# A transformer layer in fp32: z enters the down product by transposes, its half-filled tile is packed, and scales become stationary operands

### What does this kernel compute?

```python
# token stage: h = emb[ids] + 0.1 * sum over domains of (base W_exp[d]^T W_proj[d]^T) * (dom == d)
# attention layer on layernorm(h), 4 x 512 tokens, HID 256, INTER 704:
    x = x + gmix * local + (1.0 - gmix) * attn          # this x is "z" in the kernel
    h2 = rmsnorm(x, norm2_w)
    ffn = jnp.einsum('bti,oi->bto', jax.nn.silu(jnp.einsum('bth,ih->bti', h2, w1))
                     * jnp.einsum('bth,ih->bti', h2, w2), w3)
    return x + ffn
# h = h + that;  then h = h + ffn2(layernorm(h)): 256 -> 1024, a piecewise-linear gelu, -> 256, rounded to 1/256
```

### What does the change do?

- z enters first: a new call z_in writes z into the PSUM tiles of the down product as transposes (with is_transpose), four for each half of a chunk, before the products, which all accumulate onto it. The fp32 products with the identity at the end of each token tile are gone.
- The sixth tile of the activations, 64 rows high, gets the low part of those rows in its partitions 64 to 127. w_3 has its last 64 rows twice, so two products of 128 rows take the place of three of 64.
- The scale of z is given to TensorE as the stationary operand, one column per token tile broadcast with step 0, and transposed against the identity. The diagonal on DVE (z_diagonal) is gone.
- The domain numbers are kept as 4 columns of bf16 per chunk and broadcast with step 0 in the same way; the copy on DVE writes 128 x 4 elements where it wrote 128 x 512.
- The order of the calls is dealt anew in the queues of POOL, ACT, DVE and PE.

```diff
@@ gpsimd, order
             pool.wait_ge(ld_ids, 16)
+            gather(0)
             gather_doms(0)
-            gather(0)
             gather(1)
@@ vector
             def doms(c):
                 dve.wait_ge(got_doms[c], 16 * TT)
-                if c >= 2:
-
-                    dve.wait_ge(rdenT_ps, 2 * BEFORE[c] + 2)
-                nc.vector.tensor_copy(A[c].dom_cols[:, :, :], dom_all[:, c * TT:(c + 1) * TT].unsqueeze(2).broadcast_to([P, TT, P])
-                                      ).then_inc(dom_cols_ok, 1)
+                nc.vector.tensor_copy(dom_cols[:, c, :], dom_all[:, c * TT:(c + 1) * TT]).then_inc(dom_cols_ok, 1)
...
-            def z_diagonal(c):
-                dve.wait_ge(rz_ok, c + 1)
-                nc.vector.tensor_tensor(F[c].diag, idents[:, :].unsqueeze(1).broadcast_to([P, TT, P]),
-                                        msz[:, c % 2, 1, :].unsqueeze(2).broadcast_to([P, TT, P]), ALU.mult).then_inc(diag_ok, 1)
...
             def act3_split(c, j):
-                w = P if j < UP - 1 else INTER_TAIL
                 dve.wait_ge(act3_hi_ok, UP * c + j + 1)
-                nc.vector.tensor_tensor(F[c].act3_lo[0:w, j, :], F[c].act3[0:w, j, :], as32(F[c].act3_hi[0:w, j, :]), ALU.subtract
-                                        ).then_inc(act3_lo_ok, 1)
+                if j < UP - 1:
+                    nc.vector.tensor_tensor(F[c].act3_lo[:, j, :], F[c].act3[:, j, :], as32(F[c].act3_hi[:, j, :]), ALU.subtract
+                                            ).then_inc(act3_lo_ok, 1)
+                else:
+
+                    w = INTER_TAIL
+                    nc.vector.tensor_tensor(F[c].act3_hi[w:2 * w, j, :], F[c].act3[0:w, j, :], as32(F[c].act3_hi[0:w, j, :]), ALU.subtract
+                                            ).then_inc(act3_lo_ok, 1)
@@ tensor
-                    mm = nc.tensor.matmul(APS[c][2][:, t * P:(t + 1) * P], A[c].dom_cols[:, t, :], ident16[:, :], start=True, stop=True)
+                    mm = nc.tensor.matmul(APS[c][2][:, t * P:(t + 1) * P], dom_cols[:, c, t:t + 1].broadcast_to([P, P]), ident16[:, :], start=True, stop=True)
...
             def z_scale(c):
-                pe.wait_ge(diag_ok, c + 1)
+                pe.wait_ge(rz_ok, c + 1)
                 if c in (1, 2):
                     pe.wait_ge(xq_ok, KF * c)
                     pe.wait_ge(seg_ok, KF * c)
-                nc.tensor.matmul(FPS[c][3][:, :], ones[:, :], F[c].diag.rearrange("p t n -> p (t n)"), start=True, stop=True
-                                 ).then_inc(rz_ps, 1)
+                for t in range(TT):
+                    tr = nc.tensor.transpose(FPS[c][3][:, t * P:(t + 1) * P], msz[:, c % 2, 1, t:t + 1].broadcast_to([P, P]), idents[:, :])
+                tr.then_inc(rz_ps, 1)
...
+            def z_in(c, i):
+
+                pe.wait_ge(act3_ok, UP * c + UP - 1)
+                for t in range(2):
+                    for m in range(KD):
+                        nc.tensor.matmul(FPS[c][2 + i][:, t * D + m * P:t * D + (m + 1) * P], Z[c][:, m, (2 * i + t) * P:(2 * i + t + 1) * P],
+                                         idents[:, :], start=(t == 0 and m == 0), stop=False, is_transpose=True, skip_group_check=True)
+
             def down(c, i):
                 for t in (2 * i, 2 * i + 1):
                     ps = FPS[c][2 + i]
                     c0 = (t % 2) * D
                     for j in range(UP):
-                        w = P if j < UP - 1 else INTER_TAIL
                         if t == 0 and j == 0:
                             pe.wait_ge(act3_lo_ok, UP * c + UP - 1)
                         if t == 0 and j == UP - 1:
                             pe.wait_ge(act3_lo_ok, UP * c + UP)
-                        hi, lo = (x[0:w, j, t * P:(t + 1) * P] for x in (F[c].act3_hi, F[c].act3_lo))
-                        nc.tensor.matmul(ps[:, c0:c0 + D], hi, w3_lo[0:w, j, :], start=(j == 0), stop=False)
-                        nc.tensor.matmul(ps[:, c0:c0 + D], lo, w3_hi[0:w, j, :], start=False, stop=False)
-                        nc.tensor.matmul(ps[:, c0:c0 + D], hi, w3_hi[0:w, j, :], start=False, stop=False)
-                    for m in range(KD):
-                        mm = nc.tensor.matmul(ps[:, c0 + m * P:c0 + (m + 1) * P], Z[c][:, m, t * P:(t + 1) * P], idents[:, :],
-                                              start=False, stop=(m == KD - 1))
+                        cols = slice(t * P, (t + 1) * P)
+                        parts = ((F[c].act3_hi, w3_lo), (F[c].act3_lo, w3_hi), (F[c].act3_hi, w3_hi)) if j < UP - 1 else \
+                            ((F[c].act3_hi, w3_lo), (F[c].act3_hi, w3_hi))
+                        for p, (x, w) in enumerate(parts):
+                            mm = nc.tensor.matmul(ps[:, c0:c0 + D], x[:, j, cols], w[:, j, :], start=False,
+                                                  stop=(j == UP - 1 and p == 1), skip_group_check=True)
                     if t % 2:
                         mm.then_inc(ffn_ps, 1)
@@ tensor, order at the start
             pe.wait_ge(ident16_ok, 1)
-            domains(0)
             token_in(0, 0)
             token_in(0, 1)
             pe.wait_ge(exp_lo_ok, 1)
             expand(0, 0)
+            domains(0)
             expand(0, 1)
@@ host
-        "w_3": rows(a["L0_attn_w3"].T),
+
+        "w_3": rows(np.concatenate([a["L0_attn_w3"], a["L0_attn_w3"][:, -INTER_TAIL:]], axis=1).T),
```

More of the change, by code:

```diff
@@ L666, in _ @@
             widen(1)
+            mix_tanh(0, 0)
             f1_high_part()
@@ L721, in _ @@
             gelu_left(0, 0)
+            segment_number(0, 1)
             quantised(0, 1)
             gelu_right(0, 0)
-            segment_number(0, 1)
+            gelu_left(0, 1)
+            gelu_right(0, 1)
             segment_number(0, 2)
             quantised(0, 2)
+            widen(2)
+            segment_number(0, 3)
+            quantised(0, 3)
             local_out(2, 0)
[L728 to L732, removed]
             local_out(2, 1)
-            gate_tanh(2, 0)
-            gate_tanh(2, 1)
             gelu_left(0, 2)
             gelu_right(0, 2)
+            gate_tanh(2, 0)
+            quantised(0, 4)
+            gate_tanh(2, 1)
+            segment_number(0, 4)
+            attn_out(2, 0)
             gelu_left(0, 3)
             gelu_right(0, 3)
-            segment_number(0, 4)
-            attn_out(2, 0)
-            quantised(0, 4)
             z_square(1, 0)
             attn_out(2, 1)
+            z_square(1, 1)
             gelu_left(0, 4)
             gelu_right(0, 4)
+            segment_number(0, 5)
+            mix_tanh(2, 0)
+            segment_number(0, 6)
+            gelu_left(0, 5)
+            gelu_right(0, 5)
             quantised(0, 5)
             quantised(0, 6)
[L749 to L753, removed]
+            quantised(0, 7)
+            mix_tanh(2, 1)
             segment_number(0, 7)
-            quantised(0, 7)
-            mix_tanh(2, 0)
-            mix_tanh(2, 1)
+            gelu_left(0, 6)
             z_mean(1)
-            gelu_left(0, 6)
             gelu_right(0, 6)
+            token_in(3, 0)
+            token_in(3, 1)
             gelu_left(0, 7)
             gelu_right(0, 7)
-            token_in(3, 0)
-            token_in(3, 1)
             domain_rows(3)
@@ L896, in _ @@
             gelu_right(2, 4)
-            quantised(2, 5)
+            quantised(2, 4)
             segment_number(2, 5)
-            segment_number(2, 6)
             gelu_left(2, 5)
             gelu_right(2, 5)
+            quantised(2, 5)
+            quantised(2, 6)
+            segment_number(2, 6)
+            quantised(2, 7)
+            segment_number(2, 7)
+            n_in(3, 0)
+            n_in(3, 1)
             gelu_left(2, 6)
             gelu_right(2, 6)
[L904 to L908, removed]
             gelu_left(2, 7)
@@ L1354, in _ @@
             key_scans(0, 0)
-            key_scans(0, 1)
+            conv_tap(0, 3, 1)
+            key_value(0, 0)
+            queries(0, 0)
             token_norm(1, 0)
             token_norm(1, 1)
-            queries(0, 0)
+            conv_silu(0, 0)
+            conv_silu(0, 1)
+            key_scans(0, 1)
+            query_keys(0, 0)
             queries(0, 1)
-            query_keys(0, 0)
             query_keys(0, 1)
-            halo_save(0)
-            keep_ks(0)
+            conv_split(0, 0)
             norm_split(1, 0)
             norm_split(1, 1)
-            conv_silu(0, 0)
-            conv_silu(0, 1)
-            key_value(0, 0)
+            conv_first(1, 0)
+            low_part(wpw_lo, wpw_raw, wpw_hi, pw_hi_ok, pw_lo_ok)
+            halo_save(0)
+            halo_save(1)
+            conv_first(1, 1)
+            conv_tap(1, 1, 0)
+            keep_ks(0)
+            conv_tap(1, 1, 1)
             denominators(0)
-            conv_split(0, 0)
+            inverse_denominators(0)
+            value_scans(0, 0)
+            token_y(0, 0)
             key_value(0, 1)
```

(162 more changed lines are left out.)

491 lines of the change are left out of this document (227 added, 264 removed).

### Where does the old version spend its time?

How to read it: one execution, slowest core, us unless ns; L and a number is a source line. 1 busy time by engine, 2 the same in 40 slices (tenths; PEclk the granted TensorE clock), 3 DMA queues, 4 the chain that set the end, 5 groups by cost and what they waited for, 6 DMA issues and landing times.

```text
span 414.5 us, 5220 instructions
## 1 busy us (share of the span) xinstructions
PE 379.7 (92%) x1840; PEld 296.9 (72%) x1840; DVE 344.0 (83%) x647; ACT 218.4 (53%) x354; POOL 53.2 (13%) x51
## 2 busy tenths in 40 slices
PE   0484969999999899999999999999999999999994
PEld 0363767655678788766887888875788887888883
DVE  2189897999998889999987789998866547899996
ACT  3134455573343449686342459853434149948850
POOL 6721271000102710000001010000001000010000
PEclk9996968999999999999999999999999999999999
DMA  2394010002000100000010000000010000000002
GB/s 72 95 365 170 0 51 0 2 0 102 2 0 2 38 14 1 0 2 0 0 53 0 2 0 2 0 3 0 0 51 2 2 0 1 2 0 1 2 1 101
DMA packets 4905, 11.77 MB, mean 28 GB/s; under 512 B 1552, under 2 KB 1936, under 8 KB 4496
## 3 DMA queue, kind: packets, MB, share of 16 engines
q1 hardware_dynamic: 3600, 9.34, 6.0%
q0 software_dynamic: 1280, 2.11, 1.8%
HBM read 9.35 MB, written 2.10 MB: 28 GB/s over the span
## 4 chain that ended last, share of the span: by engine, by line
PE 80%; DVE 8%; POOL 4%; ACT 3%; issue 2%; DMA 1%; ACTq 0%; DVEq 0%
PE pf L1894 18%; PE pa L1894 14%; PE pf L2064 10%; PE pa L1986 5%; PE pa L1887 5%; PE pa L2064 3%; PE pf L2040 3%; PE pa L1900 2%; PE pf L2041 2%; PE pf L2042 2%; PE pf L2044 2%; PE pf L1887 2%; POOL rs L407 2%; PE pa L1927 2%; PE pa L1959 2%
## 5 line engine op out<-in xcount | busy, mean ns | idle before, releaser
L2064 PE MATMUL pf<-wf,ring 128*128 128x256 f32 x192 | 44.0, 380 | 0.0
L2064 PEld LDWEIGHTS pf<-wf,ring 128*128 128x128 f32 x192 | 36.1, 190 | 6.3 <-issue 1.3
L413 POOL TENSOR_TENSOR msz<-msz,vecs 128x4 f32<-128x4 f32 x4 | 5.4, 1352 | 158.9 <-ACT msz L539 158.9
L556 ACT ACTIVATE sact<-pf 128x512 f32<-128x512 f32 (+1 forms) x18 | 10.7, 597 | 27.6 <-PE pf L1894 27.6
L2040 PE MATMUL pf<-w_lo,ring_r 128*128 128x256 f32 x72 | 22.8, 316 | 1.1 <-DVE ring_r L1205 1.0
L1894 PE MATMUL pf<-fx_hi,wup_lo 128*128 128x512 f32 x66 | 21.3, 404 | 0.2 <-DVE ring L1199 0.2
L1894 PE MATMUL pf<-fx_hi,wup_hi 128*128 128x512 f32 x66 | 20.8, 395 | 0.0
L1894 PE MATMUL pf<-fx_lo,wup_hi 128*128 128x512 f32 x66 | 20.7, 395 | 0.0
L572 ACT ACTIVATE ring_i<-pf,b 128x512 int32<-128x512 f32 x24 | 16.2, 684 | 7.9 <-PE pf L1894 7.1
L2041 PE MATMUL pf<-w_hi,ring_r 128*128 128x256 f32 x72 | 20.2, 280 | 0.0
L2042 PE MATMUL pf<-w_hi,ring_r 128*128 128x256 f32 x72 | 20.1, 279 | 0.0
(11 more groups left out here) (309 smaller groups left out, 1083.7 us busy)
## 6 DMA issues: line engine op xcount, KB each, us to landing
out<-resid SPq DMA_DIRECT2D x8, 256.0 KB, 2.0
wup_lo_raw<-w_up SPq DMA_DIRECT2D x1, 1408.0 KB, 8.5
wf_lo_raw<-w_f SPq DMA_DIRECT2D x1, 1024.0 KB, 11.9
wf<-w_f SPq DMA_DIRECT2D x1, 1024.0 KB, 4.8
wqkv_lo_raw<-w_qkv SPq DMA_DIRECT2D x1, 768.0 KB, 4.3
w_lo_raw<-w SPq DMA_DIRECT2D x1, 768.0 KB, 10.0
wmix<-w_mix SPq DMA_DIRECT2D x1, 512.0 KB, 5.6
wexp_lo_raw<-w_exp SPq DMA_DIRECT2D x1, 256.0 KB, 2.7
```

Source lines behind the costliest of these rows:

```text
L2064: mm = nc.tensor.matmul(FPS[c][t // 2][:, (t % 2) * D:(t % 2 + 1) * D], F[c].hq[:, g % 4, t * P:(t + 1) * P], wf2[:, g, :], start=(g == 0 ...
```

### What were the times without the change?

| what | before |
|---|---|
| time, median of 3 (all) | 417.75 us (418.32, 417.75, 415.5) |
| the profiled execution: its time, its span | 416.58 us, 414.5 us |
| PE busy | 379.7 us (92%), 1840 products |
| PE weight loads busy | 296.9 us (72%) |
| DVE busy | 344.0 us (83%), 647 instructions |
| ACT busy | 218.4 us (53%) |
| POOL busy | 53.2 us (13%) |
| chain that ended last | PE 80%, DVE 8%, POOL 4%, ACT 3% |
| longest waits of PE | 9.5 us for the first domain columns, 4.4 us for the first embedding rows |

### What happened to the run time?

The edit saved 4.0% of the run time.

The changed kernel took 401.56 us (median of four, 400.93 to 402.28) against 417.19 us before (415.5 to 418.32): a ratio of 0.9596, 95% interval 0.9569 to 0.9623, or 15.6 us less.

What follows compares the result with a forecast made beforehand. TensorE was taken as the limit where the change acts, with DVE close behind. From 417.75 us, 11 us off the 12.3 relieved there and 3 us at the start gave about 404 us, 8 chances in 10 between 398 and 410.

Steps and rivals of the forecast that it cites:

- 3 us at the start: Start: embedding rows fetched ahead of domain numbers; of TensorE's 4.44 us idle for those rows, 3 us counted as gained.
- A token tile goes from 2.97 to 2.04 us, 14.9 us in all: Down product: a tile becomes 17 full products of 0.12 us, 0.93 us less, 14.9 us over 16 tiles.
- z comes back for 4.6 us: TensorE: 32 transposes cost 3.8 us, plus some 0.1 us change-over for each of eight groups, 4.6 us in all.
- z_scale saves 2.0 us: TensorE: each z_scale goes from two records in 1.13 us to four transposes in 0.63, 2.0 us less over four.
- relief of DVE: DVE loses the diagonals and most domain copies, about 1 us a chunk, which keeps it from taking TensorE's place.
- 11 of 12.3 us reach the end: TensorE is relieved of 12.3 us; 11 counted, as DVE had only 2.55 us spare in 50 and queues are reordered.
- The other side: New orders delay DVE work TensorE needs: 4.44 us in each of four chunks, 17.8 us; slower by over 1%: 0.03.

### Why was the prediction right?

The prediction was 404 us, 14 us less than before; it came to 401.56 us, 15.6 us less. The main cause is that TensorE, which has hardly an idle microsecond in the middle of the kernel (50.00 busy of 50 between 150 and 200 us before), has some 13 us less to do, and that the new order of the queues lets this reach the end. Behind a point of equal work (the first transposes of chunk 1 after its mix products) the kernel takes 310.4 us in place of 324.5, and TensorE is busy 303.0 in place of 316.5. The parts are 0.89 us less in each of 16 token tiles of the down product (2.97 to 2.08 on average), 1.9 us less in the four spreads of the scale of z (z_scale), and 3.1 us of z transposes put in. Runs show it part by part: with the three 64-row products put back alone the kernel took 408.9 us, with z put back as fp32 products 408.0 us, with the diagonals on DVE put back 406.1 us, against 401.6; behind the point of equal work they took 7.4, 5.6 and 4.5 us more than the changed kernel.

The number is nearer than its two terms. I counted 11 us where TensorE is full and 3 us at the start; it was 14.1 and 1.6, and the two misses have opposite signs, which is luck.

Point by point:

- **A token tile goes from 2.97 to 2.04 us, 14.9 us in all.** Measured: 2.02 in the first chunk, 2.08 on average, 14.2 in all. It held because it was read from starts to starts. The durations would have misled: a product is listed with 0.28 us and costs 0.12. Within the tile, most of the saving beside z is not the product that went. With the 64-row products back alone a tile in the first chunk took 2.53 us, 0.51 more, of which 0.12 is the third product and 0.39 the change of height. The Trainium skill, TensorEngine Tiling (Array Packing), section Key Properties, says that changing the tiling mode drains TensorE; the steps of 0.23 us beside a change against 0.12 elsewhere agree with it.
- **z comes back for 4.6 us.** Measured 3.1, or 3.5 with the change-over to the products behind it: the eight transposes of a chunk mostly stood in one run and changed over once, where I counted each half. The Trainium skill, Perfetto Trace Analysis, section Transposes, asks to make logical transposes as transposes and not as standard products; here an fp32 product with the identity was two records a block, the transpose one of 0.11 us, which agrees.
- **z_scale saves 2.0 us.** Measured 1.9 of steps. The working took the listed 1.13 us for the old form, which steps on after 0.96 or 0.86, and 0.63 for the new one, which steps on after 0.44, so the two readings nearly cancel. With the diagonals put back, 2.1 us of waits for DVE came on top, which I had put down only as relief of DVE.
- **11 of 12.3 us reach the end.** No discount was due: 14.1 us reached it, with 0.6 us of idle time less among them. The discount was wrong, and so was its reason; this is the step that failed. I took the new order of the queues for a risk to a gain that the forms had by themselves. It is a condition of the gain. The forms in the old order took 412.0 us, 5.2 us less than before, and the order with the old forms 419.0 us, no gain. In the old order TensorE arrived early and waited 5.8 us for the rows that DVE normalises after the down product. So "relief of DVE keeps it from taking TensorE's place" was also wrong as a reason: DVE lost only 2.5 us of 344.0, and it did take the place of TensorE where the order was not changed with the forms.
- **3 us at the start.** 1.6 at the point of equal work in the two profiled executions (90.0 to 88.4), and not by the path that I named. The earlier embedding rows brought the first transposes forward by 5.1 us and the transposes of the normalised rows not at all (33.88 before, 34.56 after). The granted clock from 20 to 80 us was 0.86 before and 0.89 after, which is worth as much as the 1.6 us. With the same code up to this point and a clock of 0.86, the kernel that has its diagonals back stood there at 90.1 us, no earlier than the kernel before. So no run shows a gain of 3 us by the order of the start against the kernel before. Against the same forms in the old order it is 2 to 4 us, as these reach the point at 92.3 us.
- **The other side: a wait of 4.44 us in each of four chunks, 421.5 us.** The mechanism is real; it was found in the kernels that had only one half of the change (waits of 2.6, 1.5 and 1.7 us with the forms in the old order), and not in the whole.

Of the 10.4 us between 412.0 (new forms, old order) and 401.6, the two profiled executions, which are 9.9 us apart, show 3.9 ahead of the point of equal work and 6.0 behind it; 4.9 of these are idle time of TensorE (12.3 against 7.4 us). Ahead of it, TensorE waited 4.2 us for the first normalised rows in the old order, where it had waited 2.6 us before the change: POOL's operation for their scales took 3.10 us in place of 1.70 where a DVE operation of 1.75 us had begun just before it. What stays open is which moves behind the point bring back the rest. Moving three pieces of work ahead of the waits in TensorE's queue alone gave 416.25 us: the wait went on to the keys that DVE makes later, and the clock fell there; a pair of moves in both queues was not tried. The traces show that the changed kernel has the two halves of the residual next to each other on DVE (143.03 and 144.22 us) and the first of two key operations ahead of the rows (148.25 and 149.08 us), and this as the cause of the rest is argued, not shown.

### What carries over to other kernels?

Cost work on a full engine from start to start in the timeline and look at the steps beside a change of form: a product of other height or type costs its neighbours time too, and filling an odd tile up to the common height may save more than the product it removes. When the busiest engine gets shorter, look at once at what it will now reach early: the engine next to it (here DVE at 83%) has its order laid out for the old pace, and the gain arrives only if all the queues are ordered anew together. Judge form and order by four kernels and not by two, since here the forms alone gave 5.2 us, the order alone nothing, and both together 15.6. Before two traces are compared at a common point, count the work ahead of it, and look at the clock that each was granted.

### What did the runs show of the hardware?

- A change between 128-row and 64-row fp32r products of 256 columns took steps of 0.22 to 0.23 us in place of 0.12 after the first product at the new height, and some 0.1 us more at the change itself, both ways: 0.39 us for going and coming back in the tile read, 0.32 as the mean of sixteen tiles ((7.1 - 16 x 0.12) / 16).
- A transposing product writes PSUM first and split products accumulate onto it; the change-over cost 0.08 us.
- A stationary operand of one column with step 0 loads as fast as a full one: the four weight loads of z_scale took 133 to 137 ns each, those of the z transposes 139 ns at least.
- An idle time of 3.13 us in TensorE was followed by products at half the speed (1.22 us for two against 0.62), and a stretch that had been granted 1.00 got 0.97, so this wait cost more than its length. A wait of 2.59 us at nearly the same place in the kernel without the moves was not followed by it (1.00), and three of ten executions with the moves show 0.979 over the whole kernel and take 412.2 to 412.7 us in place of 415.6 to 416.8.
- POOL's operation on 128x8 elements took 3.10 us where a DVE operation of 128x1536 elements had begun 0.18 us ahead of it, and 1.70 us where the same operation began 0.09 us behind it; DVE's own took 1.75 and 1.76 us.
- Kernels with the same code up to the point of equal work reached it at 88.4 to 91.3 us, in step with the clock granted from 20 to 80 us (0.89 to 0.83); the wait for the domain numbers of chunk 1 differs as well (3.8 to 4.8 us).
